# Row factors of the ternary weights spread over the partitions by TensorE, and taken from a mantissa

### Which function is being tuned?

```python
def _ternary_dequant(w):              # w: 1024 x 1024, groups of 128 along a row
    wg = w.reshape(O, I // 128, 128)
    scale = jnp.clip(jnp.mean(jnp.abs(wg), axis=-1, keepdims=True), 1e-8)
    wn = wg / scale
    q = jnp.where(wn > 0.5, 1.0, jnp.where(wn < -0.5, -1.0, 0.0))
    return (q * scale).reshape(O, I)

def _bitlinear(x, w):
    return x @ _ternary_dequant(w).T  # in value

q, k, v = (split_heads(_bitlinear(x, w)) for w in (w_q, w_k, w_v))
q, k = _apply_rope(q, cos, sin), _apply_rope(k, cos, sin)
probs = softmax(causal(q @ k.T * 64 ** -0.5))
return _bitlinear(merge_heads(probs @ v), w_o)

x = x + attention(_layernorm(x)); x = x + cross(_layernorm(x), ctx, ctx); x = x + experts(_layernorm(x))
```

### What was edited?

The ratio comes in another way. Before, it was the first scale rounded to float16, times the reciprocal of that scale, and the factor was the ratio's reciprocal: five small VectorE instructions in a tile with the multiplication of the scales. After, the factor is the first scale's mantissa with the exponent of one, by one instruction with two bitwise operations, and the ratio is the factor's reciprocal: three instructions. The factors of the value and output matrices no longer pass through HBM. TensorE multiplies a column of factors, broadcast to 128 x 128, with the identity, four times into each of four banks; ScalarE copies each bank to SBUF with the scale 1/256, and two VectorE instructions with three operands become instructions with two. The scaling of the rotation tables on GpSimd moves from after tile 7 to within tile 5. The number of output tiles in a step stays two and is only given a name (`NO`). The four new entries in the list of banks move all later ones round the five banks.

```diff
-                dve.reciprocal(inverse0[:, u:u + 1], bounds[:, u, 0, 0:1]).then_inc(first_done, 1)
-                dve.tensor_copy(high0[:, u:u + 1], bounds[:, u, 0, 0:1]).then_inc(first_done, 1)
-                dve.wait_ge(first_done, 2 * n + 2)
-                dve.tensor_tensor(ratio[:, u:u + 1], high0[:, u:u + 1], inverse0[:, u:u + 1],
-                                  ALU.mult).then_inc(ratio_done, 1)
+                factor = (factor_qk[:, m] if m < 2 else factor_vo[:, m - 2])[:, t:t + 1]
+                dve.tensor_scalar(factor.bitcast(U32), bounds[:, u, 0, 0:1].bitcast(U32),
+                                  MANTISSA, ONE_BITS, ALU.bitwise_and,
+                                  ALU.bitwise_or).then_inc(factor_done, 1)
+                dve.wait_ge(factor_done, n + 1)
+                dve.reciprocal(ratio[:, u:u + 1], factor).then_inc(ratio_done, 1)
                 dve.wait_ge(ratio_done, n + 1)
                 dve.tensor_scalar(scaleR[:, u, :], bounds[:, u, 0, :], ratio[:, u:u + 1], None,
                                   ALU.mult).then_inc(scales_done, 1)
-                factor = factor_qk[:, m] if m < 2 else factor_vo[:, m - 2]
-                dve.reciprocal(factor[:, t:t + 1], ratio[:, u:u + 1]).then_inc(factor_done, 1)
...
+    spread = {-1: [("f", 0, 0)], 4: [("f", 0, 1)],
+              max(made) + 1: [("f", 1, 0), ("f", 1, 1)]}
+    order = [c for c in spread[-1]]
     for g in range(GEND):
         order += [("qk", g, 0)] if g < GP else []
+        order += spread.get(g, [])
...
-                if n == 5:
-                    store_factors(0)
-                if n == 6:
-                    load_factors(0)
...
-                if g == 4:
-                    store_factors(1)
-                if g == max(made) + 2:
-                    load_factors(2)
                 if 0 <= g - SCORES < GP:
                     transpose_probabilities(g - SCORES)
-                if g == 4:
-                    load_factors(1)
-                if g == max(made) + 1:
-                    store_factors(2)
...
+            def spread_factors(c):
+                to = claim(c)
+                last_tile = number[2 + c[1], 4 * c[2] + 3]
+                pe.wait_ge(factor_done, last_tile + 1)
+                for t in range(4):
+                    column = factor_vo[:, c[1], 4 * c[2] + t:4 * c[2] + t + 1]
+                    last = pe.matmul(to[:, bass.ts(t, P)], column.broadcast_to([P, P]), ident[:],
+                                     start=True, stop=True)
+                last.then_inc(j_ready, 1)
...
                 if g < GP:
                     queries_and_keys(g)
+                for c in spread.get(g, []):
+                    spread_factors(c)
...
+            def factor_rows(c):
+                act.wait_ge(j_ready, ready(c))
+                if c == ("f", 1, 0):
+                    for i in range(2):
+                        act.wait_ge(*half_transposed(4 * DT - 1, i))
+                to = factor_o if c[1] else factor_v
+                act.activation(to[:, bass.ts(c[2], BANK)], bank(c)[:], ACT.Copy,
+                               scale=1.0 / W_SCALE).then_inc(freed(c)[0], 1)
...
                 for n in tiles_at(g, 1):
                     scaled_rows(n)
+                for c in spread.get(g, []):
+                    factor_rows(c)
...
+                if n == 2 * NT + 1:
+                    pool.wait_ge(tables_in, 32)
+                    for table in (cos, sin):
+                        pool.tensor_scalar(table[:], table[:], 1.0 / W_SCALE, None, ALU.mult) \
+                            .then_inc(tables_done, 1)
...
-                dve.wait_ge(factor_in, 16 * (half + 1))
-                dve.scalar_tensor_tensor(bank(c)[:], bank(c)[:], 1.0 / W_SCALE,
-                                         factor_rows[:, 0, bass.ts(half, BANK)],
-                                         ALU.mult, ALU.mult).then_inc(v_scaled, 1)
+                dve.wait_ge(*freed(("f", 0, half)))
+                dve.tensor_tensor(bank(c)[:], bank(c)[:], factor_v[:, bass.ts(half, BANK)],
+                                  ALU.mult).then_inc(v_scaled, 1)
...
-                dve.scalar_tensor_tensor(bank(c)[:], bank(c)[:], 1.0 / W_SCALE,
-                                         factor_rows[:, 1, bass.ts(c[2] % 2, BANK)],
-                                         ALU.mult, ALU.mult).then_inc(out_scaled, 1)
+                dve.tensor_tensor(bank(c)[:], bank(c)[:], factor_o[:, bass.ts(c[2] % 2, BANK)],
+                                  ALU.mult).then_inc(out_scaled, 1)
```

More of the change, by code:

```diff
@@ L9 @@
 F16 = mybir.dt.float16
+U32 = mybir.dt.uint32
+MANTISSA, ONE_BITS = 0x007FFFFF, 0x3F800000
 BF16 = mybir.dt.bfloat16
@@ L118, in program @@
     scratch = nc.dram_tensor("after_self_attention", (NB, T, D), F32, kind="Internal").ap()
-    factors = nc.dram_tensor("factors", (2, D), F32, kind="Internal").ap()
     queries = nc.dram_tensor("queries", (NB, NT, P, 2 * D), F16, kind="Internal").ap()
@@ L144, in program @@
         left = self_attention(nc, consts, banks, (w_q, w_k, w_v, w_o), rope_cos, rope_sin, x,
-                              scratch, queries, factors, A, B, Wr, br, ctx, begun, yT_last)
+                              scratch, queries, A, B, Wr, br, ctx, begun, yT_last)
         second_half(nc, consts, banks, scratch, queries, ctx, begun, left, yT_last, out)
@@ L158, in second_half_inputs, with self_attention @@
     return kept + [sb("v2", [P, 2, 2, NT, H, HD + 1], F16)] + inner
-def self_attention(nc, consts, banks, mats, rope_cos, rope_sin, x, scratch, queries, factors,
+def self_attention(nc, consts, banks, mats, rope_cos, rope_sin, x, scratch, queries,
                    A, B, Wr, br, ctx, begun, yT_last):
@@ L195, in self_attention @@
     parts = small[:, 5:8]
-    NS = 4
+    NS, NO = 4, 2
     asum = sb("asum", [P, NS, NG])
     bounds = sb("bounds", [P, NS, 3, NG])
-    high0 = sb("high0", [P, NS], F16)
-    inverse0 = sb("inverse0", [P, NS])
     ratio = sb("ratio", [P, NS])
@@ L222, in self_attention @@
     woT = sb("wT3", [P, NWH, D], F16)
-    last_set = staging("o", 2, 1)
+    last_set = staging("o", NO, 1)
     yT = sb("yT", [P, 2, DT, T], F16)
@@ L227, in self_attention @@
     xin = sb("xin", [P, D])
-    factor_rows = sb("factor_rows", [P, 2, D])
+    factor_o = sb("factor_o", [P, D])
+    factor_v = sb("factor_v", [P, D])
     wT = (wqT, wkT, wvT, woT)
@@ L275, in staged @@
         stage, below, sign, rows = last_set
-        return stage[:, n % 2], below[:], sign[:, 0], rows[:, 0]
+        return stage[:, (n - NQKV) % NO], below[:], sign[:, 0], rows[:, 0]
     NX = 2 * ERT + DT + 1
@@ L284, in experts_at @@
         return [("w", 0, c) for c in experts.get(g, [])]
-    order = []
+    spread = {-1: [("f", 0, 0)], 4: [("f", 0, 1)],
+              max(made) + 1: [("f", 1, 0), ("f", 1, 1)]}
+    order = [c for c in spread[-1]]
     for g in range(GEND):
         order += [("qk", g, 0)] if g < GP else []
+        order += spread.get(g, [])
         order += experts_at(g)
@@ L344, in self_attention @@
         w_in = [sem(f"w_in{p}") for p in range(NS)]
-        wo_in = [sem(f"wo_in{p}") for p in range(2)]
+        wo_in = [sem(f"wo_in{p}") for p in range(NO)]
         summed = sem("summed")
         scaled = sem("scaled")
-        first_done = sem("first_done")
         ratio_done = sem("ratio_done")
@@ L353, in self_attention @@
         factor_done = sem("factor_done")
-        factor_out = sem("factor_out")
-        factor_in = sem("factor_in")
         v_scaled = sem("v_scaled")
@@ L429, in weights_loaded @@
                 return w_in[n % NS], 16 * (n // NS + 1)
-            return wo_in[n % 2], 16 * ((n - NQKV) // 2 + 1)
+            return wo_in[(n - NQKV) % NO], 16 * ((n - NQKV) // NO + 1)
         def weights_transposed(n):
@@ L483, in load_weights @@
                     sp.wait_ge(signs, n - NS + 1)
-                if n >= NQKV + 2:
-                    sp.wait_ge(signs, n - 1)
+                if n >= NQKV + NO:
+                    sp.wait_ge(signs, n - NO + 1)
                 sp.dma_start(staged(n)[0], mats[m][t * P:t * P + P]) \
@@ L493, in transpose_weights @@
                         sp.wait_ge(*weights_transposed(NQKV - k))
-                after = n + NS if n < NQKV else n + 2
-                if n < NQKV - NS or NQKV <= n < 4 * DT - 2:
+                after = n + NS if n < NQKV else n + NO
+                if n < NQKV - NS or NQKV <= n < 4 * DT - NO:
                     load_weights(after)
@@ L505, in transpose_weights @@
                             .then_inc(half_transposed(n, i)[0], 16)
[L509 to L524, removed]
             def load_x(m):
@@ L596, in _ @@
                 sp.dma_start(to[:], source).then_inc(tables_in, 16)
-            for n in range(NQKV, NQKV + 2):
+            for n in range(NQKV, NQKV + NO):
                 load_weights(n)
@@ L742, in _ @@
             pe.wait_ge(zeroed, 6)
+            pe.wait_ge(consts_done, IDENT_DONE)
+            for c in spread[-1]:
```

(24 more changed lines are left out.)

### What does the profiler show before the change?

The page is one execution under the profiler, slowest core; times in us unless marked ns, Lnnn a source line. Parts: engine busy times, 40 slices in busy tenths (PEclk is TensorE's granted clock), DMA queues, the critical chain, the costliest instruction groups (busy, mean ns, idle before and its releaser), DMA issues. The chain is left out here.

```text
span 2322.5 us, 51842 instructions
## 1 busy us (share of the span) xinstructions
PE 2079.6 (90%) x19528; PEld 1351.3 (58%) x19528; DVE 1727.1 (74%) x4719; ACT 1159.6 (50%) x2658; POOL 995.3 (43%) x924
## 2 busy tenths in 40 slices
PE   1555699999999999999999999997789999989988
PEld 0333456666666666666666666665455555555544
DVE  8898577787777777777877767766677777777764
ACT  6776533333343334433333443334676677666661
POOL 4343333343344333343333433423556565655650
PEclk9777899999999999999999999998999999999999
DMA  8876556655656666565556566568968777796752
GB/s 212 184 159 139 121 123 146 143 135 149 143 131 148 130 155 143 130 159 134 142 137 149 134 142 140 127 149 212 226 160 198 178 191 187 170 210 164 182 118 69
DMA packets 740393, 358.14 MB, mean 154 GB/s; under 512 B 686248, under 2 KB 686504, under 8 KB 740144
## 3 DMA queue, kind: packets, MB, share of 16 engines
q1 hardware_dynamic: 740144, 354.82, 65.7%
HBM read 105.16 MB, written 49.29 MB: 67 GB/s over the span
## 5 line engine op out<-in xcount | busy, mean ns | idle before, releaser
L896 POOL TENSOR_TENSOR halves<-prob,halves 128x384 f16<-128x384 f32 x256 | 238.7, 932 | 555.3 <-ACT halves L829 555.3
L66 PE MATMUL ps_j<-xT,wT 128*128 128x256 f16 x3588 | 415.2, 277 | 59.5 <-DMA wT<-rows_qkv 59.4
L66 PEld LDWEIGHTS ps_j<-xT,wT 128*128 128x128 f16 x3588 | 356.0, 99 | 121.6 <-issue 60.4
L96 DVE CUSTOM_DVE_ANT_0 prob<-ps_s,mask 128x128 f32<-128x128 f32 (+1 forms) x1024 | 304.3, 353 | 126.9 <-PE ps_s L86 126.1
L1056 DVE TENSOR_TENSOR raw<-raw,cos 128x512 f32<-128x512 f32 x128 | 139.8, 1092 | 266.2 <-DMA swp<-raw 266.2
L102 ACT ACTIVATE prob<-prob,negmax 128x128 f32<-128x128 f32 x512 | 202.0, 395 | 270.0 <-DVE negmax L96 269.5
L818 ACT ACTIVATE raw<-ps_j,factor_qk 128x256 f32<-128x256 f32 x156 | 65.4, 470 | 441.2 <-PE ps_j L66 441.2
L66 PE MATMUL ps_t<-xT,wT 128*128 128x256 f16 x2300 | 259.2, 273 | 0.0
L103 ACT ACTIVATE prob<-prob,negmax 128x256 f32<-128x256 f32 x512 | 252.9, 494 | 0.0
L1562 POOL TENSOR_TENSOR halves<-prob,halves 128x768 f16<-128x768 f32 x128 | 210.8, 1647 | 90.3 <-ACT halves L1506 90.3
L66 PEld LDWEIGHTS ps_t<-xT,wT 128*128 128x128 f16 x2300 | 225.1, 98 | 36.7
(11 more groups left out here) (199 smaller groups left out, 3807.4 us busy)
## 6 DMA issues: line engine op xcount, KB each, us to landing
swp<-raw SPq DMA_DIRECT2D x512, 64.0 KB, 2.0
xin<-in_x SPq DMA_DIRECT2D x33, 512.0 KB, 4.3
kv_ahead<-in_ctx SPq DMA_DIRECT2D x16, 1024.0 KB, 5.3
x_kept<-after_self_attention SPq DMA_DIRECT2D x16, 1024.0 KB, 5.7
xres<-in_x SPq DMA_DIRECT2D x31, 512.0 KB, 4.4
after_self_attention<-xres SPq DMA_DIRECT2D x30, 512.0 KB, 3.3
queries<-q2T SPq DMA_DIRECT2D x30, 512.0 KB, 3.0
out<-x SPq DMA_DIRECT2D x10, 1024.0 KB, 4.9
```

The costliest lines, as they stand in the source:

```text
L66: last = pe.matmul(out, lhs(t[0], a), rhs(t[1], a), start=a == 0 and t is terms[0], stop=a == n_tiles - 1 and t == (0, 0))
L96: dve.tensor_tensor_reduce(scores[:, cols], bank[:, cols], hidden, scale, NO_SCORE, ALU.add, ALU.min, least[:, n:n + 1]).then_inc(done, 1)
L896: pool.tensor_tensor(halves[:, e, 1, :], prob[:, e], halves[:, e, 0, :], ALU.subtract).then_inc(prob_lo, 1)
```

### How fast was the old version?

| | |
|---|---|
| time, median of 3 runs | 2329.85 us (2328.64 to 2334.59) |
| profiled execution, its own time | 2324.65 us |
| its span | 2322.5 us |
| TensorE busy | 2079.6 us, 90% |
| VectorE busy | 1727.1 us, 74% |
| ScalarE busy | 1159.6 us, 50% |
| GpSimd busy | 995.3 us, 43% |
| mean granted TensorE clock | 0.966 |

### What was predicted before the run?

In the first 260 us TensorE was not the bound, VectorE was busiest with ScalarE near; from 300 us TensorE was full. 5 + 3.1 + 0.8 + 1 - 2, about 8 us of 2329.85, gave 2322 us, range 2313 to 2331.

### Faster or slower?

The kernel now needs 1.0% less time.

The kernel after took 2308.57 us (median of 4 runs, 2303.81 to 2309.48), beside 2331.36 us for the kernel before (median of 4 runs, the three of the table above and one more): 22.8 us less, a ratio of 0.9900 with a 95% interval of 0.9887 to 0.9913. The profiled execution took 2309.48 us with a span of 2307.4 us. That span is 15.1 us under the one of before, less than the medians say, because the profiled execution of before (2324.65 us) was 6.7 us quicker than the median of its runs.

The account below looks back on a forecast made before the run.

Parts of the forecast that it names:

- The queue of SyncE is spared six transfers, which I count as 1 us.: In SyncE's queue of transfers: six transfers fewer, counted as a saving of 1 us.
- The values' wait of 3.1 us for the factors from HBM.: At the start: the values no longer wait for factors from HBM, which cost 3.1 us once.
- The comparison's wait of 0.8 us for the rotation tables.: At the start: the large comparison no longer waits 0.8 us for the rotation tables.
- VectorE's shorter chain, 5 us.: First small reciprocal to large comparison in each tile: 0.52 us for 0.66, 4.5 us for 32 tiles, counted as 5.
- Two operands for three.: VectorE instructions with two operands instead of three should last the same, so no saving or cost.
- What was added, 2 us.: Sixteen small float32 products where TensorE waits anyway, and four copies on nearly as busy ScalarE: 2 us cost for both.
- The way to the other side that was named: ScalarE truly bounds the start; its new copies delay softmax and transposes, VectorE's saving becomes waiting: about 2333 us.
- What the start saves should be carried to the end.: TensorE is busy 30.00 of 30 us from 300 us on, so savings before that should last to the end.

### Why was the prediction wrong?

The main cause of the measured 22.8 us (2331.36 us before, 2308.57 us after) is that three stores to HBM left SyncE's queue. Each wrote columns of factors in single elements of 4 bytes and took 10.3 to 11.9 us to land, and what stood behind it landed late. Behind the first and the third a transpose kept the queue for 10.38 and 11.71 us, where such a one took 1.61 and 3.72 us in the kernel after, and all transfers behind it stood as long. Two runs on another chip, where the kernel before took 2337.43 us, show it from both sides. With these stores alone cut into 128 pieces of 16 or 32 bytes, the kernel before took 2313.32 us, 0.9904 of before, as against 0.9900 for the whole change. With them alone put back into the kernel after, where nothing reads them, it took 2327.38 us, 0.9959 of before.

The direction was right, and the time, 2322 us with a range of 2313 to 2331, was too high. The terms one by one:

- **The step that failed.** "The queue of SyncE is spared six transfers, which I count as 1 us." With these transfers gone and the old way to the ratio put back, the kernel was still 0.9917 of before, 19 us less by the ratio and 22 us by the medians; this includes the wait of the next term. The price went by the number of the transfers. How long the stores took to land, and how long the transposes behind them kept the queue, stood in the trace of before and enter no term.
- **The values' wait of 3.1 us for the factors from HBM.** It is gone, but it was a part of the same thing: the late end of the slow second store, for which SyncE stood 4.6 us ahead of the load. It isn't to be added to the queue's term.
- **The comparison's wait of 0.8 us for the rotation tables.** It is gone. No run shows what that was worth by itself.
- **VectorE's shorter chain, 5 us.** The mechanism holds for a tile: 0.53 us from the first small instruction to the comparison, as against a forecast of 0.52. Its worth in the whole kernel stays open. Alone in the kernel before it gave nothing (2340.23 us, 1.0015 of before). With the stores gone it is 2.4 or 3.6 us by the start of TensorE's step 14 (299.2 us with the old chain, 296.7 and 295.5 us in two traces of the kernel after), and 4 to 5 us by the ratios (0.9917 against 0.9900 and 0.9896), whose intervals are wider than that. VectorE was busy at the start and still not what released step 1 in the kernel before: there TensorE began its product when the weights' transpose landed, after a wait of 7.19 us.
- **Two operands for three.** As forecast, the same: 692 ns for 128 x 512 with either form.
- **What was added, 2 us.** Not seen as a loss, though no run has it alone. The first eight records of float32 products took 2.05 us at 27.5 us, long before TensorE's first other work, and the later 24 took 1.13, 1.06 and 1.06 us for each eight; ScalarE's four copies took 0.57 to 0.60 us each. The way to the other side that was named, ScalarE as the true bound with a copy that waits for the last transposes, cost it a wait of 1.2 us once.
- **"What the start saves should be carried to the end."** Mostly so: a lead of 18.1 us at step 14 became 15.1 us in the spans.

The hold can be seen from the other side, in VectorE's timeline of before:

```profile
279.60 0.42 DVE L1076 TENSOR_TENSOR y<-ps_o,rinv 128x256 f32<-128x256 f32 x1
291.67 0.69 DVE L1056 TENSOR_TENSOR raw<-raw,cos 128x512 f32<-128x512 f32 x1 [11.64 <-DMA swp<-raw]
```

The rotation of step 11 waited 11.64 us for the swapped halves, four transfers of 64 KB, each of which lands in 2.0 us at the median; in the kernel after it waited 1.58 us. The wait names the swap, but right ahead of the swap the queue stood 11.71 us at the transpose, and the store that held it is three places ahead. The releaser of a long wait has to be followed to when it was issued, and to what the queue did until then. The length of the wait alone doesn't tell: one step earlier the rotation waited 9.26 us for its swap in the kernel before and 10.35 us in the kernel after, with no such store ahead.

### What carries over to other kernels?

The price of a DMA is in its pieces and in what stands behind it in its queue, not in its bytes: 2 KB in 512 single elements took 10.3 us to land, where 512 KB of `x` take 4.3 us at the median, and the transpose behind them kept the queue for 10.38 us. If a small column must go through HBM, store it so that each partition writes its elements next to each other. In the kernel before, that edit of one line was worth the whole gain, but it leaves the factors in another order. A kernel that reads them in that order, or puts them right on the way back, wasn't run, and what that costs isn't known. And where a change takes a transfer away, read the time to landing of that transfer and the length of its neighbours in the queue's timeline before pricing it.

### What did the runs show of the hardware?

- The time of the store is not proportional to the number of pieces. Two stores of 512 elements landed in 10.3 and 11.6 us, one of 1024 in 11.9 us, and 128 pieces of 16 or 32 bytes in 1.9 to 3.2 us. The Trainium skill, page "DMA: Bandwidth & Descriptors", section "Why small descriptors are slow (HBM only)", gives a fixed overhead for each packet and each descriptor. The traces agree that small pieces are slow. But a cost for each piece alone would make the store of 1024 twice as long as those of 512, and it isn't.
- While such a store runs, a plain DMA behind it is taken by the queue at once (0.52 and 0.68 us), and a DMA transpose isn't (10.38 and 11.71 us in before, 12.02 and 13.63 us with the stores put back). Both land late: the plain loads in 12.9 and 12.6 us, as against 4.6 us in the kernel after, and the transposes in 12.4 and 15.3 us, as against 4.1 and 5.9 us. With the stores put back the plain loads landed in 14.4 and 14.6 us. So a short time in the queue doesn't say that a transfer wasn't held.
- The 16 DMA engines then moved little, though they were busy for 0.48 of the time (59 GB/s from 53.1 to 63.4 us; with the stores in 128 pieces 0.95 and 206 GB/s from 53 to 58 us). The transfer rates of before in 40 slices from 53 to 63.4 us:

```profile
GB/s 16 32 16 47 47 32 16 16 32 47 16 16 16 16 16 47 47 32 32 63 32 16 16 16 16 32 16 47 16 16 16 16 47 95 32 158 350 342 292 154
```

- A transpose issued 5.5 us after the second store, at 160.06 us, wasn't held in the queue (1.43 us), but landed after 6.3 us, where such a one takes 3.2 us in the kernel after. With the stores put back the first transpose behind the second store likewise kept the queue for 1.42 us and landed after 9.5 us, and the next kept it for 5.78 us. Whether a transpose waits for the store's writes, or for room that they take, no run here tells.
